# Routing tokens to experts in three groups through a DRAM buffer with one region per expert

### What is the reference?

```python
x = x + attention(layernorm(x), ctx, ctx, gates)     # 16 x 128 tokens, 256 wide, 8 heads
t = layernorm(x).reshape(-1, 256)                    # 2048 tokens
prob = softmax(t @ switch_w + switch_b)              # 8 experts
routes = argmax(prob)
for e in range(8):
    y = gelu(t @ w1[e] + b1[e]) @ w2[e] + b2[e]      # 256 -> 1024 -> 256
    out = where(routes == e, y, out)
x = x + out * max(prob)
```

### What was edited?

- A token's row is widened to 258 words: 256 of data, its number, and its probability. Routing is done for batches 0 to 5, 6 to 11 and 12 to 15. The first group is picked within the last pass of attention. GpSimd scatters each batch's rows to a DRAM buffer in which every expert has a region of its own.
- Each region is closed with 128 blank rows, written by eight DMAs from SyncE and ScalarE once all counts are known. A small table gives each tile's first row and expert, and SyncE loads tiles as contiguous rows.
- The normalised rows are no longer stored; they replace x in `rows`. So a pair's residual sum is stored to the output first, by `x1_store` in SyncE's loop, where there was one store of all rows at the end.
- The loops of VectorE are written out.

SyncE, its part of the loop over passes and the stage after it:

```diff
             if has(i, 2, PAIRS + 1):
                 v_load(i - 1, 1)
-            if has(i, 4, PAIRS + 4):
-                normed_store(i - 4)
             if has(i, 1, PAIRS):
                 exponent_loads(i, 1)
                 if 2 * i >= LATE + 2:
                     late_load(2 * i + 1)
                 v_load(i, 0)
+            if has(i, 2, PAIRS + 2):
+                x1_store(i - 2)
             if has(i, 1, E - 1):
                 weight_load(i + 1, 0)
             if has(i, 1, E - 1):
                 weight_load(i + 1, 1)
+        def x1_store(j):
+            if j >= 1:
+                sp.wait_ge(x1_stored, 16 * j)
+            sp.wait_ge(x1_ready, j + 1)
+            sp.dma_start(out[2 * j:2 * j + 2].rearrange("b s d -> s b d"),
+                         rows[:, 2 * j:2 * j + 2, 0:D]).then_inc(x1_stored, 16)
...
-        sp.wait_ge(x1_ready, PAIRS)
-        sp.dma_start(out.rearrange("b s d -> s b d"), rows[:, :, :]).then_inc(x1_stored, 16)
+        def sorted_load(s, u):
+            if s >= 4:
+                sp.wait_ge(tok_ready, s - 3)
+            sp.reg_load(tile_rows[u], tile_row[0:1, s:s + 1])
+            first = sp.snap(tile_rows[u], min_val=0, max_val=E * REGION - P)
+            sp.dma_start(row_ring[:, u, :], sorted_dram[ds(first, P), :]).then_inc(row_in[u], 16)
+        blank_rows(sp, 0)
+        sp.wait_ge(route_ready, 1)
+        sp.wait_ge(blanked, 16 * E)
+        sp.wait_ge(sorted_in, 16 * B)
```

GpSimd, after the last pass (the gathers of the old `move_rows` are gone, its adding scatters stay):

```diff
+        def sort(b):
+            pool.indirect_dma_start(out=sorted_dram, out_offset=bass.IndirectOffsetOnAxis(
+                ap=position[:, b:b + 1], axis=0), in_=normed_row(b, 0, RW), in_offset=None,
+                bounds_check=last_row, oob_is_err=False).then_inc(sorted_in, 16)
...
+        placed(0)
+        for b in range(0, 3):
+            sort(b)
         residual(PAIRS - 1)
+        for b in range(3, 6):
+            sort(b)
+        placed(1)
+        for b in range(*GROUPS[1]):
+            sort(b)
+        placed(2)
+        for b in range(*GROUPS[2]):
+            sort(b)
```

VectorE: the new helpers of a group, and where they stand after the last pass (`pick(0)` stands within that pass):

```diff
+        def place(g):
+            first, stop = GROUPS[g]
+            part_ = slice(first, stop)
+            dve.wait_ge(onehot_ready, g + 1)
+            dve.wait_ge(ranks_done, g + 1)
+            link(vec4, nc.vector.tensor_tensor(
+                key[:, part_, :], rank_ps[g][:, 0:E * (stop - first)].rearrange("p (b e) -> p b e", e=E),
+                onehot[:, part_, :], ALU.mult))
+            link(vec4, nc.vector.tensor_reduce(rank[:, part_], key[:, part_, :], AX_X, ALU.add))
+            nc.vector.tensor_tensor(position[:, part_], rank[:, part_], first_row[:, part_],
+                                    ALU.add).then_inc(position_ready, 1)
...
         norm_x1(PAIRS - 3)
+        place(0)
+        probabilities(0)
         divide()
...
         late_logits(PAIRS - 3)
+        pick(1)
         stats_x1(PAIRS - 1)
         norm_x1(PAIRS - 1)
+        place(1)
+        probabilities(1)
         late_logits(PAIRS - 2)
         lo(E - 1, 1)
         scales()
         late_logits(PAIRS - 1)
-        (the routing of all tokens, 40 instructions, two of them the one-hot of the place in a tile, L1349)
+        pick(2)
+        place(2)
+        probabilities(2)
+        table()
```

More of the change, by code:

```diff
@@ L52, in xattn_ffn_kernel @@
     NOWHERE = 2 * N
+    RW = D + 2
+    REGION = N + P
+    GROUPS = ((0, 6), (6, 12), (12, B))
     PAIRS = B // 2
@@ L81, in xattn_ffn_kernel @@
         weights = sb("weights", [P, E + 1, 4 * HALF], F16)
-        rows = sb("rows", [P, B, D])
+        rows = sb("rows", [P, B, RW])
         ident = sb("ident", [P, P])
@@ L143, in xattn_ffn_kernel @@
         heads = r([2, D])
-        normed = r([2, D])
+        normed = r([2, RW])
         normed_cols = r([2 * KC * P])
         squared = r([2 * D])
+        late_at = r.at
         late_cols = r([2, 2 * D])
@@ L158, in xattn_ffn_kernel @@
         magnitude, decayed, log1p, log_forget, cum, a_rows, run_max, rest, cum_max = (r([P]) for _ in range(9))
[L160 to L182, removed]
+        r = Region(late_at)
+        top, total, smallest, first_row, rank = (r([B]) for _ in range(5))
+        position = r([B], U32)
+        diff, chance, key = (r([B, E]) for _ in range(3))
+        onehot = r([B, E], BF16)
+        counts, run_tiles, run_end, run_start, ended, own, row_at, own_row, blank_row = (r([E]) for _ in range(9))
+        edges = r([E, B])
+        of_tile = r([2])
+        spread = r([2, TP])
+        blank = r([RW])
+        zeros8 = diff[:, 0, :]
+        probs = sb("probs", [P, TP])
         scatter_u = sb("scatter_u", [P, TP], U32)
-        probs = sb("probs", [P, TP])
-        gather_now = sb("gather_now", [P, 4], U32)
-        scatter_now = sb("scatter_now", [P, 4], U32)
+        tile_row = sb("tile_row", [P, TP], I32)
+        blank_first = sb("blank_first", [P, E], I32)
         r = Region()
@@ L193, in xattn_ffn_kernel @@
         y_tile = r([2, D])
-        row_ring = r([4, D])
+        row_ring = r([4, RW])
         b2_rows = r([E, D])
+        assert r.at <= late_at
         gelu_scale = sb("gelu_scale", [P, E])
@@ L215, in xattn_ffn_kernel @@
         b1sum_ps = psum[:, 3, 0:E]
[L216 to L217 removed]
+        rank_ps = [psum[:, 0, 0:P], psum[:, 1, 0:P], psum[:, 2, 0:P]]
+        total_ps = psum[:, 3, 0:E]
+        table_ps = psum[:, 1, P:P + 2 * TP]
         hidden_ps = [[psum[:, 0, :], psum[:, 1, :]], [psum[:, 2, :], psum[:, 3, :]]]
@@ L284, in xattn_ffn_kernel @@
         numbers_ready = sem("numbers_ready")
-        in_tile_ready, spread_ready = sem("in_tile_ready"), sem("spread_ready")
-        at_place_ready, chosen_done = sem("at_place_ready"), sem("chosen_done")
+        position_ready, prob_ready = sem("position_ready"), sem("prob_ready")
+        totals_done, spread_ready = sem("totals_done"), sem("spread_ready")
+        table_done, sorted_in = sem("table_done"), sem("sorted_in")
+        late_tokens_ready, blank_ready = sem("late_tokens_ready"), sem("blank_ready")
+        blank_rows_ready, blanked = sem("blank_rows_ready"), sem("blanked")
         route_ready = sem("route_ready")
@@ L379, in in_fours, with normed_row @@
                 body(s, s % 4)
-        def normed_of(j):
-            return squared.rearrange("p (q d) -> p q d", q=2) if isinstance(j, int) and j == PAIRS - 2 else normed
+        def normed_row(b, first, n):
+            return rows[:, b, first:first + n] if b < B - 2 else normed[:, b - (B - 2), first:first + n]
         class TileExperts:
@@ L397, in of, with blank_rows @@
                 return self.eng.snap(self.regs[u % 4], min_val=0, max_val=E - 1)
+        def blank_rows(eng, first):
+            eng.wait_ge(blank_ready, 1)
+            eng.wait_ge(blank_rows_ready, 1)
+            for e in range(first, first + E // 2):
+                reg = eng.alloc_register(f"blank{e}")
+                eng.reg_load(reg, blank_first[0:1, e:e + 1])
+                at_row = eng.snap(reg, min_val=0, max_val=E * REGION - P)
+                eng.dma_start(sorted_dram[ds(at_row, P), :], blank).then_inc(blanked, 16)
         GATE_LOADS, SMALL_LOADS = 2, 3
@@ L407, in load_x @@
                     sp.wait_ge(x_in[i % LOADS], 16 * (i // LOADS))
-                sp.dma_start(rows[:, 2 * i:2 * i + 2, :],
+                sp.dma_start(rows[:, 2 * i:2 * i + 2, 0:D],
                              x[2 * i:2 * i + 2].rearrange("b s d -> s b d")).then_inc(x_in[i % LOADS], 16)
@@ L508, in _ @@
                 late_load(LATE + q)
-            for i in range(1, PAIRS + 4):
+            for i in range(1, PAIRS + 2):
                 attention(i)
-            sp.wait_ge(x1_ready, PAIRS)
-            sp.dma_start(out.rearrange("b s d -> s b d"), rows[:, :, :]).then_inc(x1_stored, 16)
-            sp.wait_ge(row_in[3], 16)
+            tile_rows = [sp.alloc_register(f"tile_row{u}") for u in range(4)]
+            def sorted_load(s, u):
[8 more added lines that the diff above has]
+            sp.wait_ge(sorted_in, 16 * B)
+            for s in range(4):
+                sorted_load(s, s)
             sp.dma_start(b2_rows.rearrange("p e d -> p (e d)"),
                          b2.rearrange("e d -> (e d)").partition_broadcast(P)).then_inc(b2_in, 16)
+            for s in range(4, TILES):
+                sorted_load(s, s % 4)
             for q in range(2):
@@ L555, in _ @@
             nc.gpsimd.memset(v_tile[:, :, D:], 1.0).then_inc(presets_ready, 1)
+            for out_, step, base, mult in ((expert_below, 1, -E, 0), (region_base, REGION, 0, 0), (tile_edge, P, 0, 0),
+                                           (place_col, 0, 0, 1), (place_base, 0, 0, P)):
+                nc.gpsimd.iota(out_[:], pattern=[[step, out_.shape[1]]], base=base, channel_multiplier=mult,
+                               allow_small_or_imprecise_dtypes=True)
+            nc.gpsimd.iota(rows[:, :, D:D + 1].bitcast(I32), pattern=[[P, B], [0, 1]], base=0,
+                           channel_multiplier=1).then_inc(numbers_ready, 1)
```

(183 more changed lines are left out.)

101 lines of the change are left out of this document (8 added, 93 removed).

### What did one profiled run look like?

How to read it: one execution, slowest core, us unless ns; L and a number is a source line. 1 busy time by engine, 2 the same in 40 slices (tenths; PEclk the granted TensorE clock), 3 DMA queues, 4 the chain that set the end, 5 groups by cost and what they waited for, 6 DMA issues and landing times.

```text
span 326.9 us, 7942 instructions
## 1 busy us (share of the span) xinstructions
PE 266.0 (81%) x2277; PEld 196.7 (60%) x2277; DVE 244.1 (75%) x613; ACT 180.9 (55%) x353; POOL 134.6 (41%) x155
## 2 busy tenths in 40 slices
PE   2998299998879798655402799999999999999990
PEld 1997136655546475555301777777777777778760
DVE  4672424999999969967895487878878788887761
ACT  5455357999899797544200365445554545544530
POOL 7400013487347436046025523453544536332243
PEclk9999579999999799985555699999999999999997
DMA  5869186668747640100800612223132231312100
GB/s 144 280 194 327 31 320 212 212 204 287 239 140 271 233 154 20 49 32 32 288 3 19 205 36 50 35 38 60 24 56 36 36 50 27 48 19 26 18 9 0
DMA packets 30707, 36.50 MB, mean 112 GB/s; under 512 B 6016, under 2 KB 26688, under 8 KB 30544
## 3 DMA queue, kind: packets, MB, share of 16 engines
q1 hardware_dynamic: 23824, 29.80, 27.5%
q0 software_dynamic: 4416, 5.12, 9.4%
q10 hardware_dynamic: 2432, 1.11, 1.1%
HBM read 28.48 MB, written 8.45 MB: 113 GB/s over the span
## 4 chain that ended last, share of the span: by engine, by line
PE 62%; DVE 19%; issue 9%; DMA 5%; ACT 2%; POOL 1%; POOLq 1%; DVEq 0%; ACTq 0%; SPq 0%
PE psum L989 20%; PE psum L1008 18%; PE psum L887 6%; PE psum L833 5%; PE psum L904 4%; DVE shared L1143 3%; DVE shared L1208 2%; DVE weights L1224 2%; PE psum L976 2%; PE psum L913 2%; DVE shared L1349 2%; PE psum L820 1%; PE psum L879 1%; PE psum L823 1%; PE psum L877 1%
## 5 line engine op out<-in xcount | busy, mean ns | idle before, releaser
L798 ACT ACTIVATE shared<-psum,b_cols,gelu_scale 128x128 f32<-128x128 f32 x184 | 69.1, 456 | 83.1 <-PE psum L989 83.1
L989 PE MATMUL psum<-shared,weights 128*128 128x128 f16 x1104 | 93.5, 222 | 1.3 <-DVE shared L1389 1.2
L989 PEld LDWEIGHTS psum<-shared,weights 128*128 x1104 | 78.6, 99 | 25.3 <-issue 3.3
L1008 PE MATMUL psum<-weights,shared 128*128 x368 | 87.6, 327 | 0.8
L636 POOL DMA_INDIRECT out_dram<-shared,scatter_now x23 | 41.4, 1801 | 65.3 <-DVE shared L1419 65.3
L581 POOL COPY shared<-weights 32x256 f32<-32x256 f32 x48 | 22.2, 462 | 46.3 <-PE psum L887 42.7
L1224 DVE SCALAR_TENSOR_TENSOR weights<-weights,weight_scale 128x2048 f16<-128x2048 f32 (+1 forms) x16 | 38.0, 2378 | 0.5 <-issue 0.5
L904 PEld LDWEIGHTS psum<-shared 128*128 128x128 f32 x256 | 31.4, 198 | 9.5 <-issue 6.6
L904 PE MATMUL psum<-shared 128*128 128x96 f32 x256 | 32.6, 283 | 4.6 <-DVE shared L1143 2.7
L1399 DVE SCALAR_TENSOR_TENSOR shared<-shared,hidden_scale 128x512 f16<-128x512 f32 x46 | 34.6, 752 | 1.6
L695 ACT ACTIVATE shared<-weights 128x2048 f16<-128x2048 f32 (+1 forms) x16 | 30.5, 1908 | 4.8 <-PE psum L868 3.1
(11 more groups left out here) (180 smaller groups left out, 353.7 us busy)
## 6 DMA issues: line engine op xcount, KB each, us to landing
weights<-in_L_ffn_w_dram SPq DMA_DIRECT2D x16, 1024.0 KB, 6.7
rows<-in_x_dram SPq DMA_DIRECT2D x8, 256.0 KB, 5.0
shared<-in_ctx_dram SPq DMA_DIRECT2D x8, 256.0 KB, 4.8
shared<-in_ctx_dram SPq DMA_DIRECT2D x16, 128.0 KB, 2.2
normed_dram<-shared SPq DMA_DIRECT2D x8, 256.0 KB, 2.1
out_dram<-rows SPq DMA_DIRECT2D x1, 2048.0 KB, 9.6
late_dram<-weights ACTq DMA_DIRECT2D x4, 256.0 KB, 4.8
shared<-late_dram SPq DMA_DIRECT2D x4, 256.0 KB, 5.3
```

Of the source, the lines that this page charges most:

```text
L798: ins = nc.scalar.activation(hidden[:, q, P * c:P * (c + 1)], hidden_ps[q][c // 4][:, P * (c % 4):P * (c % 4 + 1)], ACT.Gelu_apprx_tanh, b ...
L989: last = nc.tensor.matmul(hidden_ps[q][c // 4][:, P * (c % 4):P * (c % 4 + 1)], part(e, w_at + F * k + P * c, P), tok_cols[:, q, P * (KC * ...
L1008: last = nc.tensor.matmul(out_, hid16[:, q, FC * P * j + P * c:FC * P * j + P * (c + 1)], w, start=(c == 0 and j == 0), stop=(c == FC - 1 ...
```

### How long did it take before?

| | before |
|---|---|
| median of 3 runs | 329.94 us (327.92 to 331.86) |
| time of the profiled execution | 328.72 us |
| its span | 326.9 us |
| TensorE busy | 266.0 us (81%) |
| VectorE busy | 244.1 us (75%) |
| ScalarE busy | 180.9 us (55%) |
| GpSimd busy | 134.6 us (41%) |

### What was predicted before the run?

Late weights were to lengthen five attention passes, with routing slightly shorter and the experts, bound by TensorE, unchanged: 330 + 26 - 3 = 353 us, 338 to 362 in 8 cases of 10, slower by over 1% at 0.88.

### Faster or slower?

Run time went up by 5.6%.

| | before | after |
|---|---|---|
| median time | 328.93 us (327.74 to 331.86, 4 runs) | 347.97 us (347.55 to 349.75, 4 runs) |
| span of the profiled execution | 326.9 us | 348.0 us |

The ratio is 1.0565, with a 95% interval of 1.0489 to 1.0642: the changed kernel is slower by 19 us.

The account below looks back on a forecast made before the run.

Parts of the forecast that it names:

- the attention passes: Passes i = 2 to 6 of attention: each 5 to 5.5 us longer, 25 to 27 us in all.
- The rest of the kernel: Outside the attention passes: routing gains 2 to 4 us together, and the experts, bound by TensorE, stay as they are.
- a store that waits sits ahead of the weight loads in SyncE's order: Attention passes: the new store waits for GpSimd's residual, ending at 90.41 us; weights issued at 83.42 before come after it.
- It feeds on itself: Attention passes: the next pass's residual comes later by as much, so nothing catches up over five passes.
- the loss of a pass: Each of five attention passes: ScalarE waits some 6 us, 1.0 us is given back, leaving 5 to 5.5 us.
- The landing of the weights: Attention pass: weights land about 90.4 + 0.4 + 4.9, or 95.7 to 96.5 us with the store's bytes ahead.
- ScalarE's short waits for VectorE: Attention passes: each pass gives back the 1.0 us that ScalarE idled for VectorE.
- The grouped routing: Routing, which nothing overlaps: 22 us becomes 17, less about 3 us ahead of the last logits; 2 to 4 us gained.
- the first two groups' instructions: Ahead of the last logits: the first two groups put about 3 us of instructions there.
- the expected gain of the routing: Last logits to experts: 22 us before, estimated 17 after, through fewer and smaller VectorE instructions.
- the stretch behind the last logits: Before the experts: 17 us, some 30 VectorE instructions instead of 70, then four scatters, blank rows, a 2 to 3 us load.
- The way to the other side that the forecast named: Attention: weights needed later than read, so on time; only shorter routing counts, 325 us; faster by over 1% had 0.08.

### Why was the prediction right on direction and size, and where it was off?

The forecast was 353 us (338 to 362), slower; measured were 347.97 us. Of the 5 us between them, 1.1 come from taking 330 us for the kernel of before (328.93 in the comparison), and 4.4 from the attention passes, put at 26 us and measured at 21.6. The rest of the kernel was put at 3 us gained; between the two profiled executions it gained 0.4 us, and these two lie 2 us further apart than the medians. So the direction and most of the size were right, and the last two errors nearly cancelled.

**The main cause: a store that waits sits ahead of the weight loads in SyncE's order.** The forecast said that the store of a pair's sum waits for GpSimd's residual and holds back the two weight loads issued behind it, and that ScalarE's squares then wait in each of five passes. This held. In the changed kernel ScalarE waited 27.1 us for weights, where it had waited 1.75 us before, and five passes took 81.4 us instead of 59.9. With the store moved behind the weight loads and all else kept, the kernel took 325.44 us; with only the wait put into the kernel of before, it took 346.19 us, against 328.37 us of before. The Trainium skill, "Trainium Architecture — The Big Picture", section "What's actually on the chip", says that each engine has its own instruction stream and that they synchronise only through semaphores; the changed kernel's trace agrees, as the weights need nothing of the residual, and yet they left at 100.78 us, right behind the store that the residual had released at 100.25.

**It feeds on itself, as forecast.** The residual needs ScalarE's factor, which comes after the squares, which need the weights, which wait for the residual. So nothing catches up: SyncE's weights left at 84.49, 100.78, 116.72 and 133.01 us, 15.9 to 16.3 us apart, where they left at 71.32, 83.42, 95.52 and 108.02 before.

**Mis-sized: the loss of a pass.** The forecast took "some 6 us" for ScalarE's wait and 5 to 5.5 us for the longer pass, read from one pass of the old trace, and multiplied by five. Measured were waits of 5.65, 5.31, 4.47, 4.62 and 4.83 us. The passes lost 5.8, 5.4, 3.6, 3.6 and 3.2 us, 21.6 / 5 = 4.3 us on average: with the wait they took 16.0 to 16.6 us each, while before they took 10.5, 10.9, 12.4, 12.7 and 13.5 us. So the first two lost what was forecast and the last three did not. The landing of the weights was about as forecast, 5.1 us from issue to the end of the wait in the pass at 100.78. What was taken from the old trace and did not stay was GpSimd's residual. Its multiply, beside VectorE's instruction on the weights, in the same pass before and after (timelines):

```profile
85.72 2.34 DVE L1224 SCALAR_TENSOR_TENSOR weights<-weights,weight_scale 128x2048 f16<-128x2048 f32 x1
86.54 2.43 POOL L562 TENSOR_TENSOR shared<-shared,head_rms 128x512 f32<-128x512 f32 x1 [5.00 <-ACT head_rms L749]
...
95.31 2.35 DVE L1269 SCALAR_TENSOR_TENSOR weights<-weights,weight_scale 128x2048 f16<-128x2048 f32 x1 [1.01 <-ACT weights L740]
97.75 1.05 POOL L588 TENSOR_TENSOR shared<-shared,head_rms 128x512 f32<-128x512 f32 x1 [5.12 <-ACT head_rms L762]
```

Before, the multiply overlapped VectorE's instruction, which reads two inputs from SBUF, and took 2.43 us; after, that instruction had just ended, and the multiply took 1.05 us. The multiplies that belong to the five weight loads took 1.13, 1.81 and three times 2.43 us before and 1.05 us each after. So in the first two passes 0.1 and 0.8 us were given back, and the forecast held there; in the last three it was 1.4 us each, and there the forecast was 1.4 to 2.3 us too high. The Trainium skill, "SBUF — State Buffer", section "Who interferes with whom", says that a VectorE instruction with two SBUF inputs contends with a GpSimd instruction that reads SBUF; the trace agrees, 2.43 us beside such an instruction and 1.05 us without. With the store moved behind the weights the multiply took 2.43 us in the later passes again, and with only the wait in the kernel of before it took 1.05 us. That the overlap is the reason is read from the traces; no run changed it alone. ScalarE's short waits for VectorE went too: before they were 0.88, 1.00 and 1.51 us in the last three of these passes, and the forecast counted 1.0 us for each of the five.

**The grouped routing: about as forecast in sum, otherwise in its parts.** The forecast was 5 us gained after the last logits, 3 us lost ahead of them in the first two groups' instructions, and in all 2 to 4 us gained. With only the store moved, the kernel was 2.9 us below before. In that trace the stretch from the last logits to the experts was 18.2 us instead of 22.1, and the stretch from ScalarE's squares in the last lengthened pass to the last logits 45.9 us instead of 43.9. By these two stretches the gain is 1.9 us and by the medians 2.9 us; the interval of the ratio, 0.9769 to 0.9954, holds both. The 2.1 us lost ahead of the last logits need not all be the instructions of the first two groups: from 142.4 us to the last logits TensorE's granted clock was 0.50 in that trace and 0.66 before, and no run separates the two. In the changed kernel itself these stretches were 18.5 and 47.3 us.

**Where the expected gain of the routing went.** The forecast put the stretch behind the last logits at 17 us, with some 30 VectorE instructions instead of 70 and then the last four scatters. The old trace has 54 VectorE instructions in that stretch, not 70, and six scatters were left in the new ones, not four. In the kernel with only the store moved, VectorE had the positions and probabilities of the last group ready 2.7 us after the last logits, at 165.4 us, but GpSimd's scatters ended last. They follow each other every 1.28 us (0.98 us each, the first 2.36, and 0.30 us between them), ten of them from 159.10 to 172.98 us; the last began at 172.01 and had landed 3.8 us later, and the load of the first tile took 2.0 us more. The last group's four scatters began at 168.16, because two of the second group were still ahead of them. So positions that are ready earlier gain nothing as long as GpSimd has a queue of scatters left. Letting it do the last residual ahead of the first three scatters gave 327.07 us, no gain over 325.44.

**The way to the other side that the forecast named did not occur.** It was that the weights would be needed later than read and be on time after all, with 325 us. The condition was false. With the weights issued ahead of the store the kernel takes 325.44 us, so the figure agrees, but partly by luck: it lies 5 us below the 330 us that the forecast took for before, and measured were 2.9 us below 328.37.

**Not separated:** the changed kernel is 1.8 us above the kernel of before with only the wait added, though the rest of the change is worth 2.9 us when the store does not stand in the way. So something else of the change costs 4 to 5 us. By the traces the five passes took 81.4 us with the whole change and 77.7 us with the wait alone (16.0 to 16.6 us against 15.4 to 15.8 each). The store's issue would fit part of this: from the end of the residual to the issue of the weights were 0.6 us with the store and 0.1 us with the wait alone, some 2.5 us in five passes. Its 256 KB ahead of the weights may add to it. No run had the store in that place without the rest of the change.

### What carries over to other kernels?

An engine that issues DMAs in order makes every wait ahead of an issue a wait of that issue. Before a store of results goes into such a loop, read from the trace when its data is ready and when the loads behind it must leave; here moving one statement below two others was worth 22.5 us (347.97 to 325.44). When a wait is on a ring (the load feeds the engine that makes the data that the store waits for), its price is paid in every pass, so multiply it by the passes, but read it from more than one of them: here the five passes lost between 3.2 and 5.8 us.

### What did the runs show of the hardware that was not expected?

- Late small loads can be a symptom. TensorE waited 15.8 us in the changed kernel for 6 KB exponents that had been issued behind 2 MB of weights: one such load was issued at 118.22 us and landed 6.83 us later. The Trainium skill, "DMA: Bandwidth & Descriptors", section "Queues, rings and completion order", says that on each DMA engine descriptors are consumed in ring order, and the trace agrees as far as that one load shows, 6.83 us for 6 KB behind the weights. The kernel of before with only the wait added showed 17.6 us of the same waits; when the exponents were issued ahead of the weights there, these waits went and the time did not fall (346.73 against 346.19 us), because ScalarE waited for the weights as long as before (22.9 against 23.4 us).
- TensorE's granted clock was 0.77 to 0.82 in the lengthened passes (65 to 147 us), where it was 0.93 to 1.00 in the same passes before (62 to 126 us). The levels are 1.2 and 2.4 GHz, and the values below 1.00 are means of stretches that hold both. TensorE had been idle for up to 5.2 us at a time there, waiting for exponents. The products for the scores took 765 ns on average over the kernel instead of 653. The cost of this alone was not measured.
